# First feed-forward: the low-rank down operand summed over its tiles elementwise in float32, then four matmuls a sequence

### Which function is being tuned?

```python
def _qlora_linear(x, wq, A, B):
    w = jnp.tile(wq, (1, 4))
    base = x @ w.T
    lora = x @ A.T @ B.T
    return base + lora * LORA_SCALING          # 1/2
gate = jax.nn.silu(_qlora_linear(x, w1q, a1, b1))
up = _qlora_linear(x, w3q, a3, b3)
return _qlora_linear(gate * up, w2q, a2, b2)   # w2q (512, 344), a2 (2, 1376), b2 (512, 2)
```

### What does the change do?

The two rows of `a2` are no longer used as matmul weights. Each product is multiplied elementwise by its tile's column of `a2` (one scalar a partition) and added up over the 12 tiles in float32. For rank 0 VectorE does both in one `scalar_tensor_tensor`; for rank 1 ScalarE scales into a buffer of two (`scale_rank`) and GpSimd adds (`add_rank`). At the end of a sequence each of the two sums is split once (`rank_high`, `rank_low`), and four matmuls with a matrix of ones in the right columns (`pick_row`) sum over the partitions into `tbank` (`rank_total`). The 24 calls each of `product_high`, `product_low` and `lora_down` go, as do the preparations of `a2_st`. The first sequence's `finish` moves back by one tile. The core of the diff:

```diff
-    NPR, NPS = 3, 2
+    NPR = 3
...
-        a2_raw, a2_st = sb("a2_raw", [P, NM, R]), sb("a2_st", [P, NM, P], F32R)
+        a2_raw, pick_row = sb("a2_raw", [P, NM, R]), sb("pick_row", [P, R, P], F32R)
...
-        p_hi, p_lo = sb("p_hi", [P, NPS, T], F32R), sb("p_lo", [P, NPS, T], F32R)
+        ranks, scaled = sb("ranks", [P, B, R, T]), sb("scaled", [P, 2, T])
+        rank_hi, rank_lo = sb("rank_hi", [P, R, T], F32R), sb("rank_lo", [P, R, T], F32R)
...
             def s_high(b):
-                act.wait_ge(s_made, NM * (b + 1))
+                act.wait_ge(s_made, b + 1)
                 nc.scalar.activation(s_st[:, b, :], tbank[:, :], ACT.Copy, scale=0.5).then_inc(s_hi_done, 1)
 
             def silu(b, n):
@@ -2117,11 +2119,21 @@
                     act.wait_ge(prodded, k - 1)
                 nc.scalar.activation(act_g[:, k % 2, :], gate(b, k)[:, :], ACT.Silu).then_inc(silued, 1)
 
-            def product_high(k):
+            def scale_rank(k):
+                b, n = k // NM, k % NM
+                if k == 0:
+                    act.wait_ge(loaded_a2, 16)
                 act.wait_ge(prodded, k + 1)
-                if k >= NPS:
-                    act.wait_ge(s_made, k - NPS + 1)
-                nc.scalar.activation(p_hi[:, k % NPS, :], prod[:, k % NPR, :], ACT.Copy).then_inc(p_hi_done, 1)
+                if k >= 2:
+                    act.wait_ge(ranked[1], k - 1)
+                nc.scalar.activation(scaled[:, k % 2, :], prod[:, k % NPR, :], ACT.Copy,
+                                     scale=a2_raw[:, tiles[n] // P, 1:2]).then_inc(scaled_done, 1)
+
+            def rank_high(b, r):
+                act.wait_ge(ranked[r], NM * (b + 1))
+                if b:
+                    act.wait_ge(s_made, b)
+                nc.scalar.activation(rank_hi[:, r, :], ranks[:, b, r, :], ACT.Copy).then_inc(rank_hi_done, 1)
...
-            def low_rank_up_high():
-
-                act.wait_ge(loaded_a2, 16)
-                act.wait_ge(cleared, 1)
-                nc.scalar.activation(all_groups(a2_st[:, :, :], R), repeated(a2_raw[:, :, :]), ACT.Copy).then_inc(a2_hi_done, 1)
...
             silu(0, 0)
             silu(0, 1)
             weights_high(2)
-            low_rank_up_high()
             weights_high(3)
-            product_high(0)
+            scale_rank(0)
             ln.high(act, 0)
...
             silu(1, 2)
-            product_high(12)
+            rank_high(0, 0)
+            rank_high(0, 1)
+            scale_rank(12)
+            scale_rank(13)
+            silu(1, 3)
+            scale_rank(14)
             s_high(0)
-            product_high(13)
-            silu(1, 3)
-            product_high(14)
             silu(1, 4)
-            product_high(15)
+            scale_rank(15)
...
             silu(1, 9)
-            product_high(20)
+            scale_rank(20)
             next_ln.high(act, 1)
             silu(1, 10)
             z_high(1, 1)
-            product_high(21)
+            scale_rank(21)
             silu(1, 11)
             next_ln.high(act, 2)
-            product_high(22)
-            product_high(23)
+            scale_rank(22)
+            scale_rank(23)
             z_high(1, 2)
+            rank_high(1, 0)
+            rank_high(1, 1)
             next_ln.high(act, 3)
             s_high(1)
...
+            def add_rank(k):
+
+                b, n = k // NM, k % NM
+                to, first = ranks[:, b, 1, :], scaled[:, (k - 1) % 2, :] if n == 1 else ranks[:, b, 1, :]
+                pool.wait_ge(scaled_done, k + 1)
+                if n > 1:
+                    pool.wait_ge(ranked[1], k)
+                nc.gpsimd.tensor_tensor(to, first, scaled[:, k % 2, :], ALU.add).then_inc(ranked[1], 1 + (n == 1))
...
-            low_rank_up_low()
             add_quarter(0, 1)
+            add_rank(1)
             add_quarter(0, 2)
+            add_rank(2)
             weights_low(2)
             weights_low(3)
             add_quarter(0, 3)
             z_low(0, 0)
+            add_rank(3)
             weights_low(4)
+            add_rank(4)
             down_weights_low()
             add_quarter(0, 5)
+            add_rank(5)
             weights_low(5)
...
             z_low(1, 1)
+            add_rank(19)
+            add_rank(20)
             add_quarter(1, 9)
+            add_rank(21)
             add_quarter(1, 10)
+            add_rank(22)
+            add_rank(23)
...
-                    dve.wait_ge(p_ready, j + 1)
+                    dve.wait_ge(ranked[0], j + 1)
+                    dve.wait_ge(scaled_done, j + 1)
                     dve.wait_ge(summed, 3 * (j // 4) + max(j % 4, 1))
                 nc.vector.tensor_tensor(prod[:, k % NPR, :], act_g[:, k % 2, :], ubank[:, :], ALU.mult).then_inc(prodded, 1)
 
-            def product_low(k):
-                dve.wait_ge(p_hi_done, k + 1)
-                nc.vector.tensor_tensor(p_lo[:, k % NPS, :], prod[:, k % NPR, :], p_hi[:, k % NPS, :].bitcast(F32),
-                                        ALU.subtract).then_inc(p_ready, 1)
+            def add_rank(k):
+
+                b, n = k // NM, k % NM
+                to, own = ranks[:, b, 0, :], a2_raw[:, tiles[n] // P, 0:1]
+                dve.wait_ge(prodded, k + 1)
+                if n == 0:
+                    dve.wait_ge(loaded_a2, 16)
+                    nc.vector.tensor_scalar(to, prod[:, k % NPR, :], own, None, ALU.mult).then_inc(ranked[0], 1)
+                else:
+                    dve.wait_ge(ranked[0], k)
+                    nc.vector.scalar_tensor_tensor(to, prod[:, k % NPR, :], own, to, ALU.mult, ALU.add).then_inc(ranked[0], 1)
+
+            def rank_low(b, r):
+                dve.wait_ge(rank_hi_done, R * b + r + 1)
+                nc.vector.tensor_tensor(rank_lo[:, r, :], ranks[:, b, r, :], rank_hi[:, r, :].bitcast(F32),
+                                        ALU.subtract).then_inc(rank_ready, 1)
...
-            def clear_low_rank_up():
-
-                nc.vector.memset(a2_st[:, :, :].bitcast(F32), 0.0).then_inc(cleared, 1)
+            def set_pick_row():
+
+                nc.vector.memset(pick_row[:, :, :].bitcast(F32), 0.0).then_inc(pick_set, 1)
+                dve.wait_ge(pick_set, 1)
+                for r in range(R):
+                    ones = pick_row[:, r, :].rearrange("p (g n) -> p g n", g=GROUPS)[:, 0:GROUPS - 1, r]
+                    nc.vector.memset(ones.bitcast(F32), 1.0).then_inc(pick_set, 1)
...
             multiply(1, 1)
+            rank_low(0, 0)
+            rank_low(0, 1)
             multiply(1, 2)
+            add_rank(12)
+            add_rank(13)
+            multiply(1, 3)
+            add_rank(14)
             s_low(0)
-            product_low(12)
-            product_low(13)
             add_out(0, 0)
-            multiply(1, 3)
-            product_low(14)
-            product_low(15)
+            add_rank(15)
             multiply(1, 4)
             add_out(0, 1)
...
             last_quarter()
-            product_low(22)
-            product_low(23)
+            add_rank(22)
+            add_rank(23)
             last_z_low()
+            rank_low(1, 0)
+            rank_low(1, 1)
             next_ln.low(dve, 3)
             s_low(1)
...
-            def lora_down(k):
-
-                n = k % NM
-                piece = tiles[n] // P
-                pe.wait_ge(p_ready, k + 1)
-                if n == 0:
-                    if k:
-                        pe.wait_ge(s_read, 1)
-                    else:
-                        pe.wait_ge(a2_ready, 1)
-                        pe.wait_ge(t_read, 2)
-                p = k % NPS
-                if n == 0:
-                    nc.tensor.matmul(tbank[:, :], a2_st[:, piece, :], p_hi[:, p, :], start=True, stop=False)
-                    nc.tensor.matmul(tbank[0:96, :], a2_st[:, piece, 0:96], p_lo[:, p, :], start=False,
-                                     stop=False).then_inc(s_made, 1)
+            def rank_total(b):
+
+                pe.wait_ge(rank_ready, R * (b + 1))
+                if b:
+                    pe.wait_ge(s_read, b)
                 else:
-                    nc.tensor.matmul(tbank[0:96, :], a2_st[:, piece, 0:96], p_lo[:, p, :], start=False, stop=False)
-                    nc.tensor.matmul(tbank[:, :], a2_st[:, piece, :], p_hi[:, p, :], start=False,
-                                     stop=(n == NM - 1)).then_inc(s_made, 1)
+                    pe.wait_ge(pick_set, 1 + R)
+                    pe.wait_ge(t_read, 2)
+                for r in range(R):
+                    nc.tensor.matmul(tbank[:, :], pick_row[:, r, :], rank_hi[:, r, :], start=(r == 0), stop=False)
+                    last = nc.tensor.matmul(tbank[:, :], pick_row[:, r, :], rank_lo[:, r, :], start=False, stop=(r == R - 1))
+                last.then_inc(s_made, 1)
...
             up_base(1, 2, 1)
             up_lora(1, 2, 1)
-            lora_down(11)
             up_base(1, 3, 0)
             up_lora(1, 3, 0)
-            finish(0)
```

(147 more changed lines are left out.)

### Where does the old version spend its time?

The page is one execution under the profiler, slowest core; times in us unless marked ns, Lnnn a source line. Parts: engine busy times, 40 slices in busy tenths (PEclk is TensorE's granted clock), DMA queues, the critical chain, the costliest instruction groups (busy, mean ns, idle before and its releaser), DMA issues. The chain is left out here.

```text
span 1357.2 us, 20247 instructions
## 1 busy us (share of the span) xinstructions
PE 1320.4 (97%) x6683; PEld 1055.9 (78%) x6683; DVE 1036.8 (76%) x2438; ACT 721.1 (53%) x1558; POOL 712.1 (52%) x641
## 2 busy tenths in 40 slices
PE   8899999998999999999999999999999999899999
PEld 6666667755776788888888888888888888688877
DVE  8888888876678887787787778777877878775553
ACT  3488887784454544454445545444544455443433
POOL 5589997773646443542444344335424433256643
PEclk9999999999999999999999999999999999999999
DMA  4000000101102110110111101101101001112222
GB/s 147 1 1 1 2 1 2 32 17 55 40 1 78 32 39 9 39 40 17 32 32 31 33 16 32 40 8 35 45 17 32 24 3 46 29 45 59 66 69 84
DMA packets 53335, 45.08 MB, mean 33 GB/s; under 512 B 4400, under 2 KB 42672, under 8 KB 52976
## 3 DMA queue, kind: packets, MB, share of 16 engines
q1 hardware_dynamic: 53232, 43.79, 10.9%
HBM read 41.69 MB, written 2.10 MB: 32 GB/s over the span
## 5 line engine op out<-in xcount | busy, mean ns | idle before, releaser
L1973 POOL TENSOR_TENSOR a_p_lo<-a_prob,a_p_hi 128x512 fp32r<-128x512 f32 x160 | 202.9, 1293 | 21.4 <-ACT a_p_hi L1817 20.7
L244 DVE CUSTOM_DVE_ANT_0 a_score<-a_score,mask_w 128x384 f32<-128x384 f32 (+3 forms) x384 | 196.6, 558 | 9.7 <-PE a_score L1396 7.0
L738 ACT ACTIVATE a_pt_hi<-a_ring 128x512 fp32r<-128x512 f32 x160 | 93.9, 597 | 161.8 <-PE a_ring L422 161.8
L896 POOL TENSOR_TENSOR a_rot_a<-a_rot_a,a_rot_b 128x512 f32<-128x512 f32 x79 | 102.3, 1295 | 146.5 <-DVE a_rot_b L600 146.5
L729 ACT ACTIVATE a_prob<-a_score,a_nmax 128x128 f32<-128x128 f32 (+3 forms) x256 | 132.0, 529 | 57.9 <-DVE a_nmax L244 57.8
L365 PE MATMUL a_xo<-h_hi,w_both 128*128 128x512 f32 x384 | 150.5, 392 | 1.8 <-DVE a_rot_b L600 1.4
L367 PE MATMUL a_xo<-h_hi,w_both 128*128 128x512 f32 x384 | 150.2, 391 | 0.0
L366 PE MATMUL a_xo<-h_lo,w_both 128*128 128x512 f32 x384 | 149.5, 389 | 0.0
L901 POOL TENSOR_TENSOR a_p_lo<-a_rot_a,a_p_hi 128x512 fp32r<-128x512 f32 x79 | 102.3, 1296 | 65.7 <-ACT a_p_hi L755 65.7
L580 DVE TENSOR_TENSOR a_pt_lo<-a_ring,a_pt_hi 128x512 fp32r<-128x512 f32 x160 | 108.6, 687 | 32.1 <-ACT a_pt_hi L738 31.1
L574 DVE TENSOR_SCALAR a_prob<-a_prob,a_rinv 128x128 f32<-128x128 f32 (+3 forms) x256 | 107.8, 464 | 4.8
(11 more groups left out here) (424 smaller groups left out, 3655.0 us busy)
## 6 DMA issues: line engine op xcount, KB each, us to landing
raw<-in_L_attn_wq SPq DMA_DIRECT2D x32, 256.0 KB, 2.9
raw<-in_L_attn_wo SPq DMA_DIRECT2D x32, 256.0 KB, 2.6
raw<-in_L_gate_up_t SPq DMA_DIRECT2D x20, 256.0 KB, 3.1
raw<-in_L_down_t SPq DMA_DIRECT2D x20, 256.0 KB, 3.0
raw<-in_L_attn_wk SPq DMA_DIRECT2D x8, 256.0 KB, 2.9
raw<-in_L_attn_wv SPq DMA_DIRECT2D x8, 256.0 KB, 2.9
out<-x SPq DMA_DIRECT2D x8, 256.0 KB, 2.5
x<-in_L_attn_x SPq DMA_DIRECT2D x3, 512.0 KB, 8.6
```

The costliest lines, as they stand in the source:

```text
L244: return nc.vector.tensor_tensor_reduce(scores, scores, m.mask_w[:, T - n:T], -1.0, LARGE, ALU.add, ALU.min, to)
L896: nc.gpsimd.tensor_tensor(of_a, of_a, of_b, ALU.add).then_inc(summed, 1)
L1973: nc.gpsimd.tensor_tensor(p_lo[:, mm % NP, :], prob[:, mm % NE, :], p_hi[:, mm % NP, :].bitcast(F32), ALU.subtract).then_inc(p_ready, 1)
```

### How fast was the old version?

| what | value |
|---|---|
| time, median of 3 runs | 1360.49 us (1357.92 to 1361.4) |
| the profiled execution: its span | 1357.2 us |
| TensorE busy in the span | 1320.4 us (97%) |
| VectorE, ScalarE, GpSimd busy | 1036.8, 721.1, 712.1 us (76%, 53%, 52%) |
| granted TensorE clock | 0.9 or more of full speed in each of the 40 slices |
| matmuls of `lora_down` | 48, from 337 to 410 us of the span |

### Faster or slower?

Change in run time: +1.8%.

| what | before | after |
|---|---|---|
| time, median | 1360.08 us | 1385.34 us (1382.57 to 1386.01) |
| ratio after to before | | 1.0185, 95% interval 1.0173 to 1.0198 |
| the profiled execution: time, span | span 1357.2 us | 1385.85 us, span 1384.1 us |
| the stage: its first matmul to the next stage's first | 322.76 to 415.42: 92.66 us | 324.27 to 442.19: 117.92 us |
| of it, up to the start of the last product | 83.29 us | 100.70 us |

The account below looks back on a forecast made before the run. The prediction took TensorE to bind the stage before and GpSimd to replace it over much of it after. It summed -9.4 + 4 + 6.4 = +1.0 us to 1361 us, range 1354 to 1368.

Parts of the forecast that it names:

- -9.4 us for the matmuls: In the stage on TensorE: 40 fewer matmuls, starting 0.24 us apart, free about 9.4 us.
- +4 us for the middle: Over much of the stage: GpSimd replaces TensorE as limit, back pressure and VectorE collisions lose 4 us of the gain.
- +6.4 us for the end: At the stage's end: GpSimd's queued additions and the closing steps start ScalarE's copy near 416.4, 6.4 us later.
- its busy sum (70 us): GpSimd in the stage: 39.45 us plus 31 us for 22 additions, against about 64 us of shortened stage.
- VectorE trades one operation for another and gets 2.8 us more: VectorE: each subtraction becomes a multiply-and-add, and four more full-width operations add about 2.8 us.
- ScalarE keeps its count: ScalarE in the stage: its number of operations stays the same; no time was put on it.
- The prediction's own terms for that copy: Stage's end: 413.9, then copy 0.63, subtraction 0.69 and four matmuls 0.95 us, before ScalarE's closing copy near 416.4.
- GpSimd's seven additions: Stage's end: seven in-order additions of 1.4 us behind GpSimd's subtraction at 402.8, lasting until 413.9.
- The strongest rival, 1367 us: Whole stage: GpSimd saturated from first tiles, saved matmuls become waiting, only the tail's 6.4 us remains; slower side 0.29.

### Why was the prediction wrong?

**The main cause of the 25 us: the 22 float32 additions put on GpSimd cost 18 to 20 us, the 22 multiply-and-adds put on VectorE 8 to 9 us, and the 40 matmuls taken away gave back only 2 us.** Leaving either sum out, both, or none gives these lengths of the stage, from its first low-rank (`up_lora`) matmul on. Before the change it was 86.17 us. The 6.5 us ahead of that matmul are left out, since in the three kernels that leave something out they took 8.1 us, at a fallen clock that the edits do not explain:

| us (median of the whole kernel) | with GpSimd's additions | without |
|---|---|---|
| with VectorE's multiply-and-adds | 111.42 (1385.34) | 91.87 (1365.73) |
| without | 102.26 (1376.97) | 84.08 (1358.59) |

The additions cost 19.6 us beside the multiply-and-adds and 18.2 us without them, the multiply-and-adds 9.2 and 7.8 us. The medians say the same within a microsecond: 19.6 and 18.4 us, 8.4 and 7.1 us. So the two costs nearly add up. Kernel before and kernel without both sums differ by 2.1 us in this length and by 2.0 us in the medians (interval 0.8 to 3.4 us).

By place, in the terms of the prediction, which were -9.4 us for the matmuls, +4 us for the middle and +6.4 us for the end: up to the last product the 40 matmuls gave 5.2 us and the two sums cost 22.6 us; behind its start the kernel lost 7.9 us. **The term that failed most is the 4 us for the middle: it measured 22.6 us.**

Point by point:

- *40 matmuls, 0.24 us apart, free 9.4 us.* This step failed too. Their count and spacing were right, but with them gone and both sums left out the stage shrank by 2.1 us. TensorE was busy 88.13 of 92.66 us before, which I took as proof that its work set the pace. With 40 matmuls fewer it was idle 9.1 us, not 4.5. Up to the last product 5.2 us were gained; behind its start 3.1 us were lost, because the splitting, once spread over the tiles, had become a chain after the last one. That the product, silu and one up bank form the loop which kept the rest from arriving is argued from those waits, not shown alone.
- *GpSimd becomes the limit and eats 4 us in the middle.* Right engine, wrong size: with VectorE's part it was 22.6 us. I compared its busy sum (70 us) with the time left (64 us). But an in-order list loses time also when it is not full: it was busy 74.99 of 117.92 us and still held up others, since each new addition stands in front of something that another engine wants. Two additions ahead of two weight subtractions stopped TensorE for 4.4 us; moving those subtractions ahead of them and of two quarter sums made the stage 5.7 us shorter, in one run. ScalarE waited 11.8 us for free buffers; with six buffers, and six products in the ring, that wait was gone but the stage was only 2.6 us shorter, so the rings' depth was not the main cause.
- *VectorE trades one operation for another and gets 2.8 us more.* Its multiply-and-adds were not a like trade: they took 26.0 us, 1182 ns on average, where the subtractions had taken 20.2 us, 847 ns on average. Leaving them out gave 8 to 9 us.
- *ScalarE keeps its count.* It did not: it got four closing copies, and one preparation went, 3 more in all, and each scaling took 721 ns where the high part had taken 631. No run prices this alone.
- *The end adds 6.4 us.* Close: what follows the last product's start went from 9.37 to 17.22 us, 7.9 us more, and ScalarE's closing copy began 10.9 us after that start, not 4.0. (The prediction's own terms for that copy add to 416.1, 6.1 us later than before, not 6.4.) GpSimd's seven additions stood in order behind its last split and took 1.4 us each, as foretold, but they ended 1.4 us too early to be the last link: VectorE waited until 427.40 us for a quarter sum among them, and then its own quarter sum and its two last multiply-and-adds, which the prediction had not put there, held the closing splits until 431.69 us. Of the 7.9 us, 3.1 come without either sum. I left out that the last down operand too passes through GpSimd's quarter sum: putting the closing rank matmuls behind the twelve last down matmuls made the kernel 1387.60 us, no faster.
- *Not in the sum: TensorE's clock.* After the waits of 4.4 and 8.0 us matmuls started 0.43 us apart, not 0.23; the granted clock behind the last product's start averaged 0.70, not 1.00.
- *The strongest rival, 1367 us,* had everything saved become waiting but priced only the end. It missed VectorE and the middle.

With the measured prices in place the sum is 1360.1 - 5.2 + 22.6 + 7.9 = 1385.4 us, against 1385.34 measured; the lengths that gave the prices give the total too, so this is a check of the bookkeeping only.

### What carries over to other kernels?

An engine that is 95% busy need not give back what you take from it: here it was 2 of 9.4 us. So ask which matmuls filled a wait of a loop, and price the removal by leaving the work out with nothing in its place. Work moved to an in-order helper engine is priced by who stands behind each new call, not by busy sums. A reduction put off to the end turns overlapped splits into a chain behind the last tile. And when single profiles are compared, look at a part that the edit cannot have touched: here 1.6 us of clock sat there, three times the gain that the whole lengths seemed to show.

### What did the runs show of the hardware?

VectorE and GpSimd hold each other up only for some operations. VectorE's product, with one input in PSUM, never took over 690 ns in the changed kernel; the multiply-and-add, with two large inputs in SBUF, took 736 to 2568 ns there (the rows give smallest, median, largest; first and last start):

```profile
L2363 DVE TENSOR_TENSOR f_prod<-f_act_g,f_ubank x24: 672/687/690, 332.4 to 425.0; 128x512 f32<-128x512 f32 x24
...
L2375 DVE SCALAR_TENSOR_TENSOR f_ranks<-f_prod,f_a_raw,f_ranks x22: 736/1058/2568, 338.4 to 430.9; 128x512 f32<-128x512 f32 x22
```

With GpSimd's rank additions left out its median fell from 1058 to 747 ns. A long GpSimd operation can hold it up by nearly two microseconds. In the timeline of the changed kernel the first of two started beside a 3.50 us subtraction, took 2568 ns and ended half a microsecond after it; the second took 1600 ns beside the next GpSimd sum. The subtraction itself was not lengthened (3.51 us with the multiply-and-adds left out):

```profile
357.27 3.50 POOL L2272 TENSOR_TENSOR f_d_lo<-f_d_raw,f_d_hi 128x1536 fp32r<-128x1536 f32 x1
358.14 0.69 DVE L2363 TENSOR_TENSOR f_prod<-f_act_g,f_ubank 128x512 f32<-128x512 f32 x1 [0.87 <-issue]
358.75 4.27 DVE L2375 SCALAR_TENSOR_TENSOR f_ranks<-f_prod,f_a_raw,f_ranks 128x512 f32<-128x512 f32 x2
```

The Trainium skill, "SBUF — State Buffer", section "Who interferes with whom", says that a VectorE instruction with two SBUF inputs contends with a GpSimd one that reads SBUF, and that one with at most one, outside the two-port modes, does not. The trace agrees in both halves: 2568 ns at most for the one, 690 ns for the other.

An addition of 128x512 float32 took GpSimd 1253 ns at its shortest, VectorE's like operations about 687 ns. The Trainium skill, "GPSIMD Engine Reference", section "Engine selection", puts such two-input work on GpSimd at about twice VectorE's time; the trace agrees with 1.8.
